# A four-layer graph network on one core: node work placed beside the gathers of the three sum passes, with rotated blocks of 125 nodes

**Profile.** One profiled execution on the slowest core, in us unless ns is written; L12 is line 12 of the kernel. 1 busy time (PEld: TensorE's weight loads), 2 busy tenths in 40 slices (PEclk: granted clock), 3 DMA queues, 4 the chain that ended last, 5 costly groups with the idle time before them and its releaser, 6 DMA issues. The chain is left out here.

```text
span 6183.2 us, 115373 instructions
## 1 busy us (share of the span) xinstructions
PE 3168.1 (51%) x16357; PEld 2621.3 (42%) x16358; DVE 3280.4 (53%) x10402; ACT 1261.4 (20%) x4830; POOL 4174.2 (68%) x4611
## 2 busy tenths in 40 slices
PE   4666666774555555124444449544444484444441
PEld 3665656534544544113333335333333343333331
DVE  5666666646777777753333337433333343333335
ACT  1444444434545545200000005100000020000000
POOL 3777777547777777257777773677777617777772
PEclk8778788656555655555555558655555585555555
DMA  2222222112222222112222223222222242222221
GB/s 65 53 54 53 54 54 54 34 28 56 56 56 56 56 56 56 29 47 54 55 55 54 54 53 126 87 54 54 54 54 55 58 167 55 54 54 54 54 53 41
DMA packets 233567, 358.50 MB, mean 58 GB/s; under 512 B 109905, under 2 KB 153956, under 8 KB 233060
## 3 DMA queue, kind: packets, MB, share of 16 engines
q0 software_dynamic: 131584, 273.35, 17.6%
q1 hardware_dynamic: 85484, 75.38, 3.6%
q10 hardware_dynamic: 15992, 4.80, 0.4%
HBM read 291.07 MB, written 62.12 MB: 57 GB/s over the span
## 5 line engine op out<-in xcount | busy, mean ns | idle before, releaser
L1082 PE MATMUL bank<-ring,member 128*128 x5280 | 1350.7, 436 | 1921.6 <-SPq L805 1310.7
L1082 PEld LDWEIGHTS bank<-ring,member 128*128 128x128 f32 x5280 | 1162.3, 324 | 2109.6 <-issue 2109.6
L825 POOL DMA_INDIRECT ring<-rel_table,rel_tile x1608 | 1546.9, 962 | 649.6 <-issue 453.4
L1027 DVE TENSOR_TENSOR acc<-acc,bank 128x128 f32 x2640 | 757.8, 287 | 1833.3 <-PE bank L1082 1523.0
L1172 POOL DMA_INDIRECT ring<-soft_table,src_row x880 | 854.9, 971 | 282.1 <-issue 264.5
L825 POOL DMA_INDIRECT ring<-in_x,src_tile x820 | 793.3, 967 | 254.2 <-issue 246.9
L825 POOL DMA_INDIRECT ring<-gin_table,src_tile x804 | 775.1, 964 | 250.3 <-issue 227.2
L1298 PE MATMUL bank<-ring,member 128*128 128x132 f32 x1760 | 422.9, 425 | 180.6 <-DVE ring L1401 139.5
L858 DVE TENSOR_TENSOR member<-col,node 128x512 f32<-128x512 f32 x660 | 456.5, 692 | 47.0 <-issue 46.3
L1298 PEld LDWEIGHTS bank<-ring,member 128*128 128x128 f32 x1760 | 387.2, 324 | 196.7 <-DVE ring L1401 164.0
L988 PE MATMUL bank<-own,attn_member_t 128*128 x1760 | 325.5, 342 | 261.7 <-SPq L805 231.4
(11 more groups left out here) (270 smaller groups left out, 4366.6 us busy)
## 6 DMA issues: line engine op xcount, KB each, us to landing
ring<-rel_table ACTq DMA_DIRECT2D x4096, 0.5 KB
ring<-rel_table SPq DMA_DIRECT2D x3072, 0.5 KB
ring<-gin_table ACTq DMA_DIRECT2D x2048, 0.5 KB
ring<-rel_table,rel_tile POOLq DMA_INDIRECT x1608
rel_table<-gin_nodes_rows SPq DMA_DIRECT2D x49, 512.0 KB, 2.6
rel_table<-rel_nodes_rows SPq DMA_DIRECT2D x49, 512.0 KB, 2.6
ring<-in_x SPq DMA_DIRECT2D x1536, 0.5 KB
ring<-gin_table SPq DMA_DIRECT2D x1536, 0.5 KB
```

The costliest lines, as they stand in the source:

```text
L825: pool.indirect_dma_start(out=K.ring[:, tile_slot(at), 0:D], out_offset=None, in_=table, in_offset=bass.IndirectOffsetOnAxis(ap=index[:, a ...
L1027: nc.vector.tensor_tensor(into, into, banks[u.s % 2][:, k * P:(k + 1) * P], ALU.add).then_inc(added, 1)
L1082: last = nc.tensor.matmul(banks[u.s % 2][:, k * P:(k + 1) * P], K.member[:, u.s, k, :], at_slot(K, slot[k], D), start=True, stop=True)
```

**Old kernel.**

- median of 3 runs: 6193.31 us (6189.03 to 6194.15)
- profiled execution: 6185.05 us, span of the core 6183.2 us
- GpSimd busy: 4174.2 us (68%)
- VectorE busy: 3280.4 us (53%)
- TensorE busy: 3168.1 us (51%)
- ScalarE busy: 1261.4 us (20%)
- HBM read and written: 291.07 MB, 62.12 MB

**Computes.**

```python
def _ln(x): return (x - mean(x)) / sqrt(var(x) + 1e-5)

# layer 0: gated attention
q, k, v = x[dst] @ Wq.T, x[src] @ Wk.T, x[src] @ Wv.T
h = x + segment_sum(sigmoid(sum(q * k) / sqrt(128)) * v, dst) @ Wo.T + bo
x = _ln(x + _ln(h) * gamma + beta)
# layer 1: softmax attention of 4 heads over incoming edges and a loop
x = _ln(x + _ln(softmax_sum(x @ W, att_src, att_dst) + gat_bias + x @ skip_W + skip_b) * g + b)
# layer 2 (GIN)
z = (1 + eta) * x + segment_sum(x[src], dst)
x = _ln(x + _ln(relu(relu(z @ W1.T + b1) @ W2.T + b2)) * gamma + beta + x)
# layer 3 (REL), two relational convolutions, R = 8
h = relu(x @ sw1 + segment_sum((x @ w1[r])[edge_type, src], dst) + x) + b1
y = h @ sw2 + segment_sum((h @ w2[r])[edge_type, src], dst) + b2
x = _ln(x + y)
```

**Modification.**

- **Blocks of 125.** The nodes form 50 blocks of 125. They begin at a node chosen from the data (`K.base`), a multiple of 125, and wrap around the end of the node list. With that start the last item of each block is never later than a number known when the program is written (`last_units`). Items stay at 880.
- **Rotated lists.** Early in the program the three edge lists are copied twice behind one another to HBM, a new stage (`turn_lists`) finds the start, and the lists are loaded again from there. Node numbers are relabelled, `x` is loaded and the output stored by computed rows.
- **One stage in place of two.** `sums_and_nodes` replaces `sum_items` and `node_pass` for GIN, REL 1 and REL 2. The node work of a block is written into the engines' programs one to five units behind the block's last item, between the sums of later units. Its buffers are single, except the rows to be stored, and the joins that GpSimd did in the GIN node pass are on VectorE.
- **Who brings tiles.** In these passes ScalarE brings none (`by_act` is empty); GpSimd gathers 820 instead of 804, SyncE still brings 12.
- The attention and softmax stages and their node passes keep their form, with 50 blocks.

```diff
-        self.blocks = -(-nodes // P)
-        self.tail = nodes - (self.blocks - 1) * P
+        self.size = max(n for n in range(1, P + 1) if nodes % n == 0)
+        self.blocks = nodes // self.size
+        self.whole_tiles = edges // P
...
+def turn_lists(nc, g, K):
+
...
+            chained(nc.vector.tensor_tensor(before[:, :, :], bcast(dst_f[:, :, P - 1], 1, NB),
+                                            rows_f[:, 0, :].unsqueeze(2).broadcast_to([P, NB, G]), ALU.is_lt))
+            nc.vector.tensor_reduce(tiles_before[:, :], before[:, :, :], AX.X, ALU.add).then_inc(tiles_counted, 1)
...
+            dve.wait_ge(totals, 1)
+            chained(nc.vector.scalar_tensor_tensor(score[:, :], K.bank[0][:, 0:NB], float(NB), score[:, :], ALU.mult, ALU.add))
+            chained(nc.vector.tensor_reduce(best[:, :], score[:, :], AX.X, ALU.max))
+            chained(nc.vector.tensor_scalar(score[:, :], score[:, :], best[:, :], None, ALU.is_ge))
+            chained(nc.vector.tensor_tensor(score[:, :], score[:, :], rows_f[:, 0, :], ALU.mult))
+            chained(nc.vector.tensor_reduce(K.base[:, :], score[:, :], AX.X, ALU.max))
+
+            chained(nc.vector.tensor_scalar(less[:, :, :], dst_f[:, :, :], K.base[:, :], None, ALU.is_lt))
+            nc.vector.tensor_reduce(less_sum[:, :], less.rearrange("p g c -> p (g c)"), AX.X, ALU.add).then_inc(less_counted, 1)
...
+        def reload(eng, engine, lists):
+            eng.wait_ge(edge_known, 1)
...
+            first = nc.values_load_multi_w_load_instructions(
...
+            for a in lists:
+                for part, start, count, shaped in edge_pieces(g):
+                    eng.dma_start(part(rows[a]), shaped(K.twice[a][bass.ds(first + start, count)])).then_inc(reloaded, 16)
+
+        @block.sync
...
-        def load_nodes(eng, first, last):
-            with eng.Fori(first, last) as b:
-                eng.dma_start(K.x[:, bass.ds(b, 1), :].rearrange("p a d -> p (a d)"),
-                              x[bass.ds(b * P, P), :]).then_inc(K.x_loaded, 16)
+        def load_nodes(eng, engine, first, last):
+            for b in range(first, last):
+                if (b - first) % 5 == 0:
+                    row = nc.values_load_multi_w_load_instructions(
+                        K.first_row[0:1, b:b + 5], engines=(engine,), min_val=0, max_val=g.nodes - g.size,
+                        skip_runtime_bounds_check_because="blocks begin within the nodes")[1]
+                eng.dma_start(K.x[0:g.size, b, :], x[bass.ds(row[(b - first) % 5], g.size), :]).then_inc(K.x_loaded, 16)
...
+            nc.vector.scalar_tensor_tensor(flat(dst_f), flat(dst_f), K.base[:, :], wraps[:, 0, :], ALU.subtract, ALU.add)
+            chained(nc.vector.scalar_tensor_tensor(flat(src_f), own_f.rearrange("p g c -> p (g c)"), K.base[:, :],
+                                                   wraps[:, 1, :], ALU.subtract, ALU.add))
...
-                sp.dma_start(into[:, 0:G - 1, :],
-                             W[n][0:whole].rearrange("(g r c) -> r g c", r=P, c=P)).then_inc(K.lists_loaded, 16)
-                sp.dma_start(into[0:full, G - 1, :],
-                             W[n][whole:whole + full * P].rearrange("(r c) -> r c", c=P)).then_inc(K.lists_loaded, 16)
-                sp.dma_start(into[full:full + 1, G - 1, 0:rest],
-                             W[n][whole + full * P:g.edges].rearrange("(r c) -> r c", r=1)).then_inc(K.lists_loaded, 16)
+                for part, start, count, shaped in edge_pieces(g):
+                    sp.dma_start(part(into), shaped(W[n][start:start + count])).then_inc(K.lists_loaded, 16)
...
+                for start in (0, g.edges):
+                    act.dma_start(twice[start:start + g.edges].rearrange("(a b) -> a b", a=g.size),
+                                  W[n].rearrange("(a b) -> a b", a=g.size)).then_inc(K.twice_filled, 16)
 
...
+            nc.vector.memset(K.x[:, :, :], 0.0)
...
+            tiles = g.tile_units * UNIT
+            wraps = K.member[:, 0:2, :, :].rearrange("p a k d -> p (a k d)")[:, 0:tiles]
+            nc.vector.tensor_scalar(wraps, K.src_tile[:, :], K.base[:, :], float(g.nodes), ALU.is_lt, ALU.mult).then_inc(relabel, 1)
+            dve.wait_ge(relabel, 1)
+            nc.vector.scalar_tensor_tensor(K.src_tile[:, :], K.src_tile[:, :], K.base[:, :], wraps, ALU.subtract, ALU.add)
...
+def last_units(g):
+
+
+    ends = [(k * P * g.whole_tiles + (2 * P - 3) * g.blocks) // (P * g.blocks) + k - 1 for k in range(1, g.blocks + 1)]
+    return [min(g.units - 1, e // UNIT) for e in ends]
...
+def due(ready, n, lag):
+
+    return [k for k, u in enumerate(ready) if u + lag == n]
...
+def sums_and_nodes(nc, g, K, kind, name, table, index, row_list, out, affine=None):
...
+        by_sp, by_act = tiles_by_row(g, BY_SP), []
...
+        def _(sp):
+            by_row.load_list(sp, row_list)
+            sp.wait_ge(by_row.list_in, 16)
+            tell_landed_and_bring(sp, g, gathered, landed, by_row, by_sp)
...
+            def enter(k):
+                dve.wait_ge(added, (ready[k] + 1) * UNIT)
+                if gin:
+                    reach(dve, turned, k)
+                    nc.vector.scalar_tensor_tensor(z_in[:, :], x(k), K.eta1[:, :], acc(k), ALU.mult, ALU.add).then_inc(input_ready, 1)
+                    return
+                nc.vector.tensor_tensor(joined[:, :], acc(k), own(k), ALU.add).then_inc(input_ready, 1)
+                if not last_one:
+                    dve.wait_ge(input_ready, k + 1)
+                    reach(dve, row_turned, k)
+                    nc.vector.scalar_tensor_tensor(z_in[:, :], joined[:, :], 0.0, K.rel_b1[:, :], ALU.max, ALU.add).then_inc(row_ready, 1)
...
+            nc.vector.memset(K.acc[:, :, :], 0.0).then_inc(cleared, 1)
+            dve.wait_ge(cleared, 1)
+            for n in range(N + NODE_TAIL):
+                if n < N:
+                    members(n)
+                for k in due(ready, n, 3) if gin else ():
+                    join(k)
+                    count_out(k, 1, joined[:, :], joined_ready[1], 2 * k + 2)
+                for k in due(ready, n, 4) if gin else due(ready, n, 2) if last_one else ():
+                    if last_one:
+                        reach(dve, stored[k % 2], 16 * (k // 2))
+                        normalize(k, 1, rows[:, k % 2, :], joined[:, :]).then_inc(row_ready, 1)
+                    else:
+                        reach(dve, row_turned, k)
+                        normalize(k, 1, x(k), joined[:, :]).then_inc(row_ready, 1)
+                for k in due(ready, n, 5 if gin else 2) if not last_one else ():
+                    copy_rows(k)
+                if 1 <= n <= N:
+                    for k in range(UNIT):
+                        add(n - 1, k)
+                for k in due(ready, n, 2) if gin else ():
+                    count_out(k, 0, layer[:, :], layer_ready, k + 1)
+                for k in due(ready, n, 1):
+                    enter(k)
+                    if last_one:
+                        count_out(k, 1, joined[:, :], input_ready, k + 1)
...
+            def store(k):
+                if not last_one:
+                    act.wait_ge(rows_made, 3 * k + 1)
+                    reach(act, stored[k % 2], 16 * (k // 2))
+                    nc.scalar.copy(rows[:, k % 2, 0:4 * D], bank_low[:, :]).then_inc(rows_act, 1)
+                    act.wait_ge(rows_act, k + 1)
+                    act.wait_ge(rows_dve, 2 * k + 1)
+                    act.dma_start(out[k * B:(k + 1) * B, :], rows[0:B, k % 2, :]).then_inc(stored[k % 2], 16)
...
+            act.wait_ge(by_row.list_in, 16)
+            by_hand = RowsOfEngine(g, by_row, act, mybir.EngineType.Activation, by_act, ROWS_PER_UNIT)
+            for n in range(N + NODE_TAIL):
+                for k in due(ready, n, 5) if gin else ():
+                    store(k)
+                for k in due(ready, n, 4) if gin else ():
+                    turn_row(k)
+                for k in due(ready, n, 3) if gin else ():
+                    root_of(k, 1)
+                for k in due(ready, n, 2):
+                    if gin:
+                        show(k)
+                        root_of(k, 0)
+                    else:
+                        store(k)
+                for k in due(ready, n, 1):
+                    if gin:
+                        apply(k)
+                    elif last_one:
+                        root_of(k, 1)
+                    else:
+                        turn_row(k)
+                by_hand.at_unit(n)
...
+            def sums(n):
+                slot = tile_slots(nc, mybir.EngineType.PE, K, Step(n, 0, 1))
+                after_landed(pe, K, g, landed, Step(n, 0, 1))
+                pe.wait_ge(member_ready, n + 1)
+                reach(pe, added, (n - 1) * UNIT)
+                for k in range(UNIT):
+                    last = nc.tensor.matmul(banks[n % 2][:, k * P:(k + 1) * P], K.member[:, n % RING, k, :],
```

(149 more changed lines are left out.)

157 lines of the change are left out of this document (138 added, 19 removed).

**Estimate beforehand.** GpSimd's gathers, 1.27 us each, were taken to bound each sum pass. The terms gave 6193 - 409 + 61 + 31 + 25 + 7 + 20 = 5928 us; predicted 5935 us, range 5885 to 6010.

**Effect.** The edit saved 0.97% of the run time.

| | before | after |
|---|---|---|
| median | 6191.17 us (6183.19 to 6194.15, 4 runs) | 6129.35 us (6125.75 to 6135.36, 4 runs) |
| ratio | | 0.9903, 95% interval 0.9888 to 0.9919 |
| profiled span | 6183.2 us | 6123.9 us |

The kernel is 1% faster. The forecast was 5935 us, range 5885 to 6010, so the sign was right, but 194 us of the 256 us between the 6191 us before and the forecast did not come.

What follows compares the result with a forecast made beforehand.

Steps and rivals of the forecast that it cites:

- What bounds a pass: GIN, REL 1 and REL 2 sum passes: GpSimd bounds each, 804 gathers nearly back to back in 1020 us, 1.27 us each.
- What leaves the path: Node work behind GIN, REL 1 and REL 2 moves beside the gathers: 174, 146 and 89 us, about 409 us saved.
- That both engines fit on average: In a merged pass TensorE needs under 800 us of 1040 and VectorE about 550 us, so both fit beside the gathers.
- The allowance for stalls: Stalls in the merged passes, with GpSimd only two to three units ahead early in a pass: 20 us in all.
- the block's chain in REL 1: A REL 1 block chains VectorE, TensorE, ScalarE and about 5 us of TensorE products before the next sums.
- The strongest way to the other side: Node chains stall gathers 3.5 us a block in GIN and REL 1: 350 us, kernel about 6260 us; slower: 0.03.
- The tails: Last blocks finish behind the last gather and their rows must land: 15 + 10 + 6 us, 31 us given back.
- The 16 gathers given to GpSimd: 16 more gathers in each of three passes at 1.27 us: 61 us given back.
- Preparation and fiftieth block: New list stage some 20 us, graph stage 5 us more; fiftieth block in the remaining node passes about 7 us.

**Why the prediction was right in sign and wrong in size.**

**The main cause.** The node work of GIN, written beside the gathers, made TensorE, VectorE and ScalarE hand results to one another within the same unit (four items) of their in-order programs. TensorE stood still 191 us for z_in, VectorE's input to GIN's first product, and 165 us for VectorE's new x, and VectorE 239 us for TensorE's table rows: three handovers a block. The mean period of a block became 24.46 us where its gathers need 20.8 us, GpSimd ran out of free ring slots (108 us), and 101 us of work remained behind the last gather. GIN grew from 1207 to 1251 us where 139 us were to be gained. With every step of a block written one unit behind the step that feeds it, and all the work kept, those waits were 22, 2 and 13.5 us, GIN took 1083.5 us and the kernel 5962.09 us, ratio to the kernel before 0.9616 against 0.9903 for the change. The numbers of TensorE, VectorE and ScalarE instructions in the stage, their stores and the mean granted clock (0.65) were the same in both. That the same work then fits beside the gathers shows that neither its amount nor its stores nor the clock were the limit.

**What bounds a pass: right before, wrong after in GIN.** The prediction said that GpSimd's gathers bound each pass, at 1.27 us each. In REL 1 and REL 2 they still do: 1053 and 1054 us for 820 gathers, where 820 x 1.27 is 1041 us. In GIN the bound moved to the chain of handovers; TensorE's sums waited only 34 us for landed tiles, against 291 us in REL 1, and 407 us in GIN once its steps were spread.

**What leaves the path: right.** The three node passes, 174, 146 and 89 us, are gone as stages; in REL 2 one block's work is left behind the last sums.

**That both engines fit on average: right, and not enough.** Over the whole of GIN TensorE was busy 685 us and VectorE 580 us (forecast under 800 and about 550 us). Busy shares say nothing of how long a result takes to go round between engines that wait in order.

**The allowance for stalls: the step that failed.** The prediction allowed 20 us of stalls in all, without a row that gave that size, and named the block's chain in REL 1 as the danger. What the runs showed in its place is some 180 us in GIN alone. Measured: GpSimd waited for the ring 108 us in GIN, 11 us in REL 1 and 10 us in REL 2. REL 1 also stores 500 KB a block and makes the same row products, but has a shorter chain, from z_in through one transpose to the rows. GIN has two products and two layer norms before that transpose, over five units, so that the last steps of one block stand in the unit of the first steps of the next. That this length is what tells the two apart was not tested by itself. The strongest way to the other side that the prediction named, node chains that stall the gathers, was this very mechanism, priced at 3.5 us a block in both stages and thought unlikely (slower: 0.03); in GIN it cost 24.46 - 20.8 = 3.7 us a block, some 180 us over 50 blocks, and in REL 1 nearly nothing. That the kernel still came out faster is due to REL 1 and REL 2 alone.

**The tails: too small.** Forecast 15, 10 and 6 us; measured from last to next first gather 101, 24 and, to the end, 13.5 us. In GIN it is the arrears of the stalled chain (33.8 us once the chain was spread), so it comes from the same failed step. In REL 1 it is the last units, the node work of the last block, its landing and the barrier.

**Attempts at the order within a unit.** Sums ahead of node products on TensorE alone made it worse (6166.35 us); member matrices a unit early and rows copied after the additions as well brought 6098.19 us, still with GIN at 1227 us. Both left the exchange within a unit, so they moved waits: VectorE's wait for the output of GIN's second product, 4 us in the changed kernel, became 188 and 263 us.

**The 16 gathers given to GpSimd: right.** Forecast 20 us a pass; tested in REL 2. With ScalarE's tiles by rows put back in REL 2 alone, that stage went from 1067.8 to 1042.8 us and the kernel to 6101.71 us.

**Preparation and fiftieth block: right.** Forecast 25 + 7 us, measured 25.2 us up to the first gather of the kernel and 6.5 us more up to GIN.

**Blocks of 125: a cost the prediction did not see.** It did not show in the merged kernel, where stores have time, but with GIN put back as a sum pass and a node pass the node pass took 266 us in place of 188, and the kernel 6161.14 us. With each store of 125 rows split into 112 and 13 the node pass took 194 us and the kernel 6103.09 us (ratios to the kernel before 0.9953 and 0.9845). With one store of 125 rows five of its packets were under way at once for 80% of the pass, and 105 GB/s went out; with the split store, and with 128 rows before the change, it was mostly 15 or 16 while a large store was under way, and 137 GB/s. The Trainium skill, page "DMA: Bandwidth & Descriptors", section "Why a DMA increments its semaphore by 16 and not by 1", says that a DMA is spread over the largest number of engines up to 16 that divides the slowest dimension of both its sides. By that rule 125 rows use 5 engines, 112 use 16 and 13 use 13; the traces agree, with five packets at once for 125 rows and up to 16 for 128 and 112. So the merged GIN as written was no gain over a separate one with that store: 1251 us against 1220 us.

**What to carry to other kernels.**

Before work is moved beside a stream that bounds a stage, count the handovers between in-order engines within one step of the loop, not only the busy time: put each consumer a step behind its producer, and allow for the steps that are then left behind the end of the stream (33.8 us here). To see whether the stream still bounds the stage, look at what the consumer of the stream waits for; if the wait for landed data all but vanishes, the bound has moved. When a block size changes, look at the row counts of its stores as well.

**What the runs showed that was not expected.**

Waits between the engines are not a loss by themselves. In REL 1 of the changed kernel VectorE waited 231 us for the table rows, nearly as long as the 239 us in GIN, and TensorE 124 us for z_in, while the gathers went on at their pace: TensorE still had 291 us of waiting for tiles to give up. In GIN it had 34 us.

Swapping node work and sums within a unit changed which waits were seen (165 us to 4 us for x) while the stage got 41 us longer. A wait that is taken away shows nothing unless the stage's own length moves.

Each indirect gather took a little longer beside node work, 979 ns on average in REL 1 and REL 2 against 962 ns before. Over 1,640 gathers that is 28 us, as much as separates the two passes' 1053 and 1054 us from 1041 us. Which of the added work causes it was not tested.

The wait of 85.3 us for the store of 125 rows, against 1.2 us for 128 rows, came with 2% fewer bytes a store.
